# The turn between two steps of a pipelined two-layer block: key copies, statistics, placement and scatters in another order

**Profile.** One profiled execution on the slowest core, in us unless ns is written; L12 is line 12 of the kernel. 1 busy time (PEld: TensorE's weight loads), 2 busy tenths in 40 slices (PEclk: granted clock), 3 DMA queues, 4 the chain that ended last, 5 costly groups with the idle time before them and its releaser, 6 DMA issues.

```text
span 2562.4 us, 60447 instructions
## 1 busy us (share of the span) xinstructions
PE 1972.9 (77%) x16313; PEld 1273.8 (50%) x16391; DVE 1711.6 (67%) x4514; ACT 1358.8 (53%) x2969; POOL 1316.8 (51%) x1808
## 2 busy tenths in 40 slices
PE   2677777777777749998498888888888888888454
PEld 1455555545455539998144444444444444444232
DVE  3577676666777532221589988889889898998222
ACT  1354444444444524443177766677667776777411
POOL 1145454545545431111337766766667666765645
PEclk7899898888889869999599999999999999999766
DMA  6122222222222123343222222222122222221143
GB/s 187 49 70 84 61 81 59 70 72 62 80 62 81 46 72 124 121 126 92 55 56 72 77 65 66 76 75 73 56 81 72 64 73 69 70 67 44 51 139 114
DMA packets 172289, 199.50 MB, mean 78 GB/s; under 512 B 32158, under 2 KB 135918, under 8 KB 172016
## 3 DMA queue, kind: packets, MB, share of 16 engines
q1 hardware_dynamic: 157680, 165.87, 23.1%
q0 software_dynamic: 14336, 30.50, 3.9%
HBM read 120.11 MB, written 79.27 MB: 78 GB/s over the span
## 4 chain that ended last, share of the span: by engine, by line
PE 37%; DVE 17%; issue 15%; DMA 12%; POOL 8%; SPq 5%; ACT 5%; DVEq 1%; POOLq 0%; ACTq 0%
PE OB L861 6%; DVE MX L1351 6%; PE AB L822 5%; PE CS L844 5%; PE CS L1033 5%; PE AB L1021 4%; DMA max_dram<-MTS 3%; DMA parts_dram<-PARTS 3%; DMA QS<-max_dram 2%; SPq L486 2%; PE MI L885 2%; PE AB L826 2%; DVE KM L1333 2%; POOL QK L1644 2%; SPq L481 1%
## 5 line engine op out<-in xcount | busy, mean ns | idle before, releaser
L1351 DVE TENSOR_REDUCE MX<-AB 128x2 f32<-128x512 f32 (+1 forms) x1408 | 925.1, 681 | 242.6 <-PE AB L822 119.5
L708 ACT ACTIVATE PT<-CS 128x512 f32<-128x512 f32 x1408 | 759.8, 602 | 184.9 <-PE CS L844 149.1
L844 PE MATMUL CS<-QS,KM 128*128 128x256 bf16 (+1 forms) x3072 | 538.5, 270 | 8.9 <-issue 3.7
L822 PE MATMUL AB<-KM,QS 96*128 96x512 bf16 x1024 | 397.5, 404 | 54.4 <-DVE MX L1351 24.6
L861 PE MATMUL OB<-PT,VB 128*32 128x256 f32 (+1 forms) x6144 | 385.8, 369 | 6.6 <-ACT PT L708 0.4
L844 PEld LDWEIGHTS CS<-QS,KM 128*128 128x128 bf16 x3072 | 282.1, 102 | 172.9 <-ACT PT L708 33.8
L861 PEld LDWEIGHTS OB<-PT,VB 128*32 128x32 f32 x6144 | 162.6, 109 | 150.9 <-issue 76.7
L822 PEld LDWEIGHTS AB<-KM,QS 96*128 96x128 bf16 x1024 | 102.0, 100 | 192.0 <-DVE MX L1351 120.2
L1654 POOL TENSOR_TENSOR RMS<-RMS,NHALF 128x32 f32<-128x32 f32 x32 | 174.4, 5450 | 4.8 <-POOL RMS L1652 3.9
L1709 POOL DMA_INDIRECT xs<-H,SIDX x128 | 135.4, 1058 | 75.4 <-issue 38.2
L1722 POOL DMA_INDIRECT GY<-ys,GIS x128 | 140.3, 1096 | 59.0 <-issue 30.0
(11 more groups left out here) (265 smaller groups left out, 3679.4 us busy)
## 6 DMA issues: line engine op xcount, KB each, us to landing
parts_dram<-PARTS SPq DMA_DIRECT2D x192, 128.0 KB
QS<-parts_dram SPq DMA_DIRECT2D x384, 64.0 KB
MB<-mod_dram SPq DMA_DIRECT2D x64, 320.0 KB, 3.4
xs<-KM SPq DMA_DIRECT2D x32, 385.0 KB, 3.2
KU<-parts_dram SPq DMA_DIRECT2D x64, 192.0 KB
KM<-xs SPq DMA_DIRECT2D x71, 128.0 KB, 2.1
ys<-OT SPq DMA_DIRECT2D x71, 128.0 KB, 1.7
KU<-parts_dram SPq DMA_DIRECT2D x64, 128.0 KB
```

What stands on the lines that cost most here:

```text
L708: nc.scalar.activation(PT[:, (2 * G + kb) % 4, g0 * w:g1 * w], CS[n % 3][:, :], ACT.Exp).then_inc(e_exp.sem, 1)
L822: mm(bank[:, :].rearrange("p (j t) -> p j t", j=2), QS[0:ROWS, o, c, q * P:q * P + P], KM[0:ROWS, o, j:j + 2, c, :], start=True, stop=True ...
L844: x = mm(CS[n % 3][:, g * w:g * w + w], KM[:, o, j, c, kb * P:kb * P + P], QS[:, o, c, T - w:T], start=(g == 0), stop=bool(L), skip_group_ ...
L1351: v.tensor_reduce(dst, src, AX.X, ALU.max).then_inc(e_amax.sem, 1)
```

**Old kernel.**

| | us |
|---|---|
| median of 3 runs | 2561.69 (2560.03 to 2568.23) |
| the profiled execution | 2564.21 |
| its span | 2562.4 |

**Task.**

```python
h = _layernorm(x) * (1 + ca) + sa
x = x + ga * attention(h)          # layer 0: rope, causal softmax, 16 heads of 8
                                   # layer 1: two softmaxes per head (32 maps of width 4), no mask
h = _layernorm(x) * (1 + cb) + sb  # "second norm"
x = x + gb * experts(h)            # layer 0: best 2 of 8 experts; layer 1: best 1 of 8, with a capacity
```

**Patch.** The key copies of VectorE move: in layer 0 from positions 2 and 3 of slot 9 to 0 and 1, in layer 1 from (7,3), (8,1), (8,3), (9,0) to (7,1), (7,3), (9,0), (9,1). The second norm's statistics move from (0,3) and (1,2) to the start of the step and (0,0). `place_rows`, the second half of the placement, moves from (9,1) to (1,0) of the next step. Layer 1's `combine` and the first norm's statistics are spread over more slots. On GpSimd the scatters move: layer 0's first pair behind the scaling of the attention output, layer 1's `rows_out` behind the squares, in both ahead of the second norm's scaling.

```diff
--- before.py
+++ after.py
@@ -1241,6 +1241,8 @@
                         dve.wait_ge(s_x, 16 * (NB // 4 - 1))
                     for s in range(SLOTS):
                         units = list(chunk(L, s)) if s2 else []
+                        if s5 and s == 0:
+                            stats(i - 2, 1, e_x1, e_st2, e_ag2, e_h2, 0)
                         for k in range(4):
                             for u in units[k:k + 1]:
                                 maxima(i + 1, u)
@@ -1263,12 +1265,14 @@
 
                     s1, s2, s3, s4, s5, s6 = stages(i)
                     if not isinstance(i, int) or i + 3 < NB:
-                        if L and s == 2:
-                            combine(i + 3, k)
-                        if (s, k) in ((4, 0), (4, 2)) if L else (s, k) in ((2, 2), (3, 2)):
-                            stats(i + 3, 0, e_x2 if L else None, e_stats, e_aggr, e_xn, int((s, k) in ((4, 2), (3, 2))))
-                    if s5 and (s, k) in ((0, 3), (1, 2)):
-                        stats(i - 2, 1, e_x1, e_st2, e_ag2, e_h2, s)
+                        if L and (s, k) in ((2, 2), (3, 0), (4, 0)):
+                            combine(i + 3, s - 1)
+                        if (s, k) in ((4, 2), (5, 1)) if L else (s, k) in ((2, 2), (3, 2)):
+                            stats(i + 3, 0, e_x2 if L else None, e_stats, e_aggr, e_xn, int((s, k) in ((5, 1), (3, 2))))
+                    if s5 and (s, k) == (0, 0):
+                        stats(i - 2, 1, e_x1, e_st2, e_ag2, e_h2, 1)
+                    if s6 and (s, k) == (1, 0):
+                        place_rows(i - 3, bass.ds((i - 3) * QB, QB))
                     if s4 and (s, k) == (1, 3):
                         wait(dve, e_tok, L, i - 1)
                         wait(dve, e_rsl if L else e_ao, L, i - 2)
@@ -1311,7 +1315,7 @@
                     if s5 and (5, 2) <= (s, k) <= (8, 0):
                         route(i - 2, s, k)
                     if s5 and (s, k) == (8, 0):
-                        place(i - 2, 0)
+                        place(i - 2)
                     if s4 and (s, k) == (8, 2):
                         b = i - 1
                         wait(dve, e_y, L, b)
@@ -1320,12 +1324,11 @@
                         v.tensor_tensor(YG[:, :, :], MI[:, 0:T].rearrange("p (q d) -> p q d", q=QB),
                                         MB[:, 0, :].unsqueeze(1).to_broadcast([P, QB, D]), ALU.mult
                                         ).then_inc(e_yg.sem, 1)
-                    if s5 and (s, k) == (9, 1):
-                        place(i - 2, 1)
-                    if s1 and (s, k) in (((9, 2), (9, 3)) if L == 0 else ((7, 3), (8, 1), (8, 3), (9, 0))):
+                    masked = [(7, 1), (7, 3), (9, 0), (9, 1)] if L else [(9, 0), (9, 1)]
+                    if s1 and (s, k) in masked:
 
                         b, o = i + 2, (ph + 2) % 3
-                        j = [(7, 3), (8, 1), (8, 3), (9, 0)].index((s, k)) if L else k - 2
+                        j = masked.index((s, k))
                         if j == 0:
                             wait(dve, e_ku, L, b)
                             wait(dve, e_cmm, L, b - 3)
@@ -1412,12 +1415,8 @@
                         wait(dve, e_wt, L, b, 3)
                         v.tensor_tensor(L2[:, :], L2[:, :], M1[:, :], ALU.subtract).then_inc(e_wt.sem, 1)
 
-                def place(b, part):
-
-                    tiles = bass.ds(b * QB, QB)
-                    if part:
-                        place_rows(b, tiles)
-                        return
+                def place(b):
+
                     wait(dve, e_posps, L, b)
                     wait(dve, e_pos, L, b - 1)
                     v.tensor_tensor(POS[:, :, :], MI[:, 0:QB * NEXP].rearrange("p (q e) -> p q e", q=QB),
@@ -1583,10 +1582,6 @@
 
                 def step(i, ph):
                     s1, s2, s3, s4, s5, s6 = stages(i)
-                    if s6 and L:
-                        rows_out(i - 3, ph)
-                    if s6 and L == 0:
-                        tokens_out(i - 3, ph, 0)
                     if s5:
 
                         b = i - 2
@@ -1602,6 +1597,8 @@
                                             RS[:, 0:32].rearrange("p (a q g) -> p a q g", a=NG, q=QB)[
                                                 :, :, q, :].unsqueeze(3).to_broadcast([P, NG, 4, 8]),
                                             ALU.mult).then_inc(e_ao.sem, 1)
+                    if s6 and L == 0:
+                        tokens_out(i - 3, ph, 0)
                     if s4 and L == 1:
 
                         b = i - 1
@@ -1623,6 +1620,8 @@
                         wait(pool, e_aou, L, b, own=w_pool)
                         wait(pool, e_ss, L, b - 1, own=w_pool)
                         g.tensor_tensor(SQ[:, :, :], AOU[:, :, :], AOU[:, :, :], ALU.mult).then_inc(e_sq.sem, 1)
+                    if s6 and L:
+                        rows_out(i - 3, ph)
                     if s5:
 
                         b = i - 2
```

**After the run.** New time over old: 1.068, so slower.

The changed kernel takes 2734.14 us (median of 4 runs, 2733.76 to 2747.67) where the kernel before takes 2562.03 us (4 runs). The ratio is 1.068, with a 95% interval of 1.0643 to 1.0718.

A forecast was written before the change was run, and what follows sets the result against it. Three places were to decide: VectorE's late turn in the first layer, transposes of the maxima in the second, and GpSimd's row work there. 2562 - 15 - 20 + 60 = 2587 us, range 2535 to 2630.

The forecast's parts named there:

- a loss of 60 us forecast: Second layer, GpSimd: row work between squares and second norm's scaling makes TensorE's transpose 2.5 us late in 29 steps; 70 us, 60 kept.
- 0.7 us of slack: Second layer: GpSimd's second-norm scaling ended at 2000.67, TensorE's transpose of it began at 2001.34; 0.7 us between.
- The earlier statistics give back about 1.5 us: Second layer: the second norm's statistics, moved earlier on VectorE, offset about 1.5 us of the row work's 5.1 us.
- As some is absorbed: Second layer: of about 70 us lost through late transposes of the scaled second norm, only 60 us stay.
- The strongest way to the other side: Second layer: GpSimd, its queue empty after the turn, fits row work in before the scaling is needed; only gains stay, near 2535 us.
- The 15 us gained in layer 0: First layer's turn: key copies directly behind the negated maxima end TensorE's 34.0 us wait; half counted, about 15 us, as query loads follow.
- The 20 us gained in layer 1: Second layer, VectorE: transposes of the maxima, 42.8 us of TensorE's waits, come some 0.7 us earlier; about 20 us at most.

**Why the prediction failed: right cause, a loss of 60 us forecast where 178 us were lost.**

**The main cause.** In layer 1 the change puts GpSimd's row work (four operations that fill the rows and two indirect transfers, 5.4 us) between the squares of the attention output and the scaling of the second norm. GpSimd works this stretch in program order and without a wait for another engine, and TensorE, in its own program order, transposes the scaled norm and later the attention output. Moving that row work alone, in the kernel before, made it 2741.2 us against 2569.9 us, and layer 1 168.2 us longer. Putting it and the second half of the placement back in the changed kernel gave 2545.3 us against the same 2569.9 us, and layer 1 was 178.0 us shorter, 5.7 us a step. How the 9.8 us between the two divide into the placement and what it does together with the rest is open. That the row work alone and the whole change both have the ratio 1.068 is in part chance: the change also lost 13 us in layer 0 and gained 28.7 us by its other moves in layer 1.

**Where the 5.7 us a step come from.** 4.4 us are TensorE's wait for the scaled norm (92.5 us in 21 waits). Another 1.7 us are slower matmuls: TensorE's busy time over layer 1 was 975.6 us against 923.7 us with row work and placement back, for the same instructions, at a granted clock of 0.92 against 0.98. That is 6.1 us, a little more than the 5.7 us: other waits shrink, and not every slower matmul need lie where TensorE is waited for. The Trainium skill, "TensorE: Matmul & The Clock Gate", section "Part 1: The HAM clock gate (the "warmup" mystery)", says that the clock is gated by how busy the array has been and that 1.2 GHz is the idle state. The trace agrees: behind a wait of 4.4 us the granted clock was 0.58 for 3.8 us, and 16 matmuls took 1.86 us instead of 1.00 us.

**The prediction's term for this loss, point by point.** It said: 5.1 us of row work, less 0.7 us of slack and about 1.5 us from earlier statistics, makes some 2.5 us a step, 70 us, of which 60 stay. These terms make 2.9 us, or 84 us in its 29 steps, so the sum was short by its own numbers. The mechanism was right; the term was mis-sized, 60 us where row work and placement cost 178.0 us.
- The row work was 5.4 us, nearly as read.
- "The earlier statistics give back about 1.5 us" failed. GpSimd's row of operations starts from RS, a reciprocal that VectorE computes in slot 1, and RS came 11.1 us behind the negated maxima before (2057.24 to 2068.35) and 11.2 us after (2045.12 to 2056.28). In the changed kernel GpSimd stood idle for 5.35 us ahead of that, waiting for RS. The placement's 1.6 us in slot 1 stood in front of RS in place of the statistics, and the empty queue of GpSimd was of no use; only the 0.9 us by which it had been late to RS came back (the squares ended 16.6 us behind the negated maxima before, 15.7 us after). Before, then after:

```profile
2057.24 1.13 DVE L1254 TENSOR_SCALAR NM<-MX 128x64 bf16<-128x64 f32 x1
2068.35 0.55 DVE L1276 RECIPROCAL RS<-TOK 128x64 f32<-128x64 f32 x1
2070.07 0.41 POOL L1610 TENSOR_TENSOR RSL<-RS,LAMSEL 128x64 f32<-128x64 f32 x1
2076.11 0.38 PE L935 MATMUL MI<-CON,H 128*128 128x128 f32 x2
```
```profile
2045.12 0.30 DVE L1256 TENSOR_SCALAR NM<-MX 128x64 bf16<-128x64 f32 x1
2056.28 0.54 DVE L1280 RECIPROCAL RS<-TOK 128x64 f32<-128x64 f32 x1
```

- Subtracting that 0.9 us and the 0.7 us of slack from 5.4 us leaves 3.8 us; the wait measured 4.4 us. Most of the rest is TensorE, which was ready for the transpose sooner: it began 18.9 us behind the negated maxima before (2076.11), and stood ready for it 18.4 us behind them in the changed kernel (2063.52, where the wait of 4.43 us begins).
- "As some is absorbed" failed. The row work moved alone cost 168.2 us in 31 steps, 5.4 us each: 4.5 us of wait for the scaled norm (90.4 us in 20 waits) and 1.6 us of slower matmuls, less what other waits gave back. That this comes to the length of the row work is the sum of these three, not a rule. TensorE was busy for 85% of layer 1 before and VectorE for 88%, which left little room to make up for a stop; that this is why nothing was absorbed is argued, not shown.
- The clock was not in the sum at all. TensorE's busy time grew by 1.7 us a step, 52 us in layer 1, at the lower granted clock.

**The strongest way to the other side** was that GpSimd reaches the squares early enough since its queue is empty after the turn. The 5.35 us of idle time show that the queue was empty, and the unmoved RS shows why that did not help. For this case the prediction gave 2535 us, where its own gains of 15 and 20 us make 2527 us.

**The 15 us gained in layer 0 did not come.** The prediction saw that key copies stood behind a placement that waited for scatters, 34.0 us of TensorE's waits, and counted half as gained since the loads of the query parts come next. They come at practically the same moment: with the copies first and layer 0's scatters and placement back in the old step, layer 0 took 793.7 us against 795.0 us, and the waits, 34.0 us for copies and 45.5 us for loads before, were 70.4 us for loads and 6.6 us for VectorE's maxima. Even the 34.0 us were not firm: in the kernel with only layer 1's row work moved, whose layer 0 is unchanged, they were 25.6 us for copies and 52.5 us for loads, nearly the same sum. As changed, layer 0 lost 13 us, which the prediction had not counted. These 13 us go away with the first scatters and the placement put back together; which of the two it is was not tried, though TensorE's waits for the scaled norm in layer 0 were 1.9 us before, 13.7 us in 23 steps as changed, and 2.5 us with both put back.

**The 20 us gained in layer 1 were right in kind.** With row work and placement back, layer 1 was 28.7 us shorter than before, and TensorE's waits for the negated maxima fell from 37.6 us in 24 steps to 17.6 us in 25, 0.9 us a step where 0.7 us was forecast. The gain stood hidden behind the 178 us. Which of the other moves brought the 28.7 us about was not tried.

**A second place where the same stretch bites.** With the row work behind the scaling but ahead of the attention output, the kernel took 2699.7 us, and TensorE waited 3.2 us in each step for that output instead. Only with the transfers behind both was it 2597.4 us, and then the statistics at the start of the next step waited 3.3 us for the residual, GpSimd's last work. In this layer the slack of GpSimd is in the turn, in front of RS, and the change took the row work out of exactly there.

**What to carry to other kernels.**

Find the input that releases a run of work on an engine in which it waits for no other engine, and ask on which side of it the engine stands idle: work moved from before that input to behind it delays the end of the run by its full length, less only the time by which the engine had been late to the input, even on an engine with idle time left (GpSimd was busy for 65% of layer 1). Of the consumer at the end, which takes its work in order, only the slack comes off that (0.7 us here). A part of the idle time that is in front of the input gives nothing back, because nothing moves the input. Where the consumer is TensorE, look at the granted clock behind the new wait as well, and add the slower matmuls to the sum.

**What the runs showed of the hardware that was not expected.**

- The loss of clock is a good part of the loss of a wait. At waits of 4.4 us in each step the granted clock over layer 1 was 0.92 and TensorE's busy time 975.6 us; with waits of 3.2 us for the attention output instead, 0.93 and 985.2 us; with waits for the scaled norm of 0.8 us, 0.96 and 943.2 us; with none, 0.98 and 923.7 us. The busy time thus grew no less with waits of 3.2 us than with waits of 4.4 us.
- An indirect transfer holds GpSimd for 1.0 to 1.1 us, and the first of two stands 1.1 us behind the last operation in front of it with no releaser shown; 0.3 us pass between the two: 3.5 us for two transfers, of which 2.1 us count as busy.
